# Stacking the keys of the first attention: selection matmuls and copies, or DMAs inside SBUF

**Profiler page.** The page is one execution under the profiler, slowest core; times in us unless marked ns, Lnnn a source line. Parts: engine busy times, 40 slices in busy tenths (PEclk is TensorE's granted clock), DMA queues, the critical chain, the costliest instruction groups (busy, mean ns, idle before and its releaser), DMA issues.

```text
span 769.1 us, 9895 instructions
## 1 busy us (share of the span) xinstructions
PE 665.0 (86%) x3944; PEld 423.8 (55%) x3944; DVE 487.8 (63%) x649; ACT 314.9 (41%) x459; POOL 216.9 (28%) x247
## 2 busy tenths in 40 slices
PE   4599797778968999999889999798978789899986
PEld 2234445556845556666456775344445467667754
DVE  2534968986666776677514355449689856666753
ACT  2213042132415765656644443240420335486651
POOL 1140773432102222211113351406733320121100
PEclk9799998979988999999979999999989799999999
DMA  9600000000010000000000013000000000000000
GB/s 336 269 0 1 1 0 1 1 0 2 1 61 1 3 2 2 3 2 2 2 1 1 1 56 123 0 1 0 1 1 0 1 1 1 0 4 3 17 16 28
DMA packets 4693, 18.18 MB, mean 24 GB/s; under 512 B 1188, under 2 KB 2726, under 8 KB 3496
## 3 DMA queue, kind: packets, MB, share of 16 engines
q1 hardware_dynamic: 4648, 17.55, 6.1%
HBM read 16.24 MB, written 1.05 MB: 22 GB/s over the span
## 4 chain that ended last, share of the span: by engine, by line
PE 62%; DVE 28%; ACT 5%; issue 3%; DMA 1%; SPq 0%; POOL 0%; DVEq 0%
PE PS L613 6%; PE PS L468 6%; PE PS L845 5%; PE PS L469 5%; DVE mx L1278 4%; DVE PS L1082 4%; PE PS L859 4%; PE PS L801 3%; PE PS L826 3%; PE PS L725 2%; PE PS L530 2%; PE PS L716 2%; PE PS L878 2%; PE PS L735 2%; DVE xm L1052 2%
## 5 line engine op out<-in xcount | busy, mean ns | idle before, releaser
L1278 DVE TENSOR_REDUCE mx<-PS 128x2 f32<-128x1024 f32 (+1 forms) x96 | 117.1, 1220 | 49.1 <-PE PS L801 35.5
L1566 ACT ACTIVATE probs<-PS 128x1024 f32<-128x1024 f32 x96 | 98.0, 1021 | 59.9 <-PE PS L826 59.7
L1778 POOL CAST mxs<-mx 128x8 fp32r<-128x8 f32 x32 | 6.1, 191 | 202.8 <-DVE mx L1278 202.8
L1708 POOL TENSOR_TENSOR xm<-xm,xaP 128x1024 f32<-128x1024 f32 x20 | 45.2, 2271 | 31.0 <-DVE xm L1052 31.0
L845 PE MATMUL PS<-probs,vp 128*32 128x256 f32 x768 | 52.9, 395 | 0.0
L587 PE MATMUL PS<-vhi,sel 128*128 128x512 f32 x64 | 38.4, 601 | 16.3 <-DVE xc L1097 4.9
L826 PE MATMUL PS<-qst,kst 64*128 64x256 f32 x384 | 41.2, 292 | 9.9 <-ACT probs L1566 8.7
L1082 DVE TENSOR_TENSOR PS<-PS,kS 128x512 f32<-128x512 f32 x64 | 43.5, 685 | 9.4 <-PE PS L590 9.3
L826 PEld LDWEIGHTS PS<-qst,kst 64*128 64x128 f32 x384 | 33.9, 189 | 17.6 <-ACT probs L1566 12.7
L1716 POOL TENSOR_TENSOR sq<-sq,rr 128x512 f32<-128x512 f32 x16 | 20.4, 1276 | 81.9 <-DVE sq L1097 81.9
L468 PE MATMUL PS<-xm,wr 128*128 128x512 f32 x72 | 38.8, 621 | 5.4 <-DVE xm L1052 4.5
(11 more groups left out here) (214 smaller groups left out, 1528.3 us busy)
## 6 DMA issues: line engine op xcount, KB each, us to landing
wa<-in_wa SPq DMA_DIRECT2D x1, 3328.0 KB, 23.5
wr<-in_w SPq DMA_DIRECT2D x3, 1024.0 KB, 4.9
xm<-in_sel SPq DMA_DIRECT2D x1, 1536.0 KB, 10.4
wr<-in_w SPq DMA_DIRECT2D x1, 1280.0 KB, 13.1
wa<-in_wa SPq DMA_DIRECT2D x1, 1280.0 KB, 7.7
wr<-in_w SPq DMA_DIRECT2D x1, 1152.0 KB, 5.2
X<-in_x SPq DMA_DIRECT2D x2, 512.0 KB, 5.3
C<-in_ctx SPq DMA_DIRECT2D x1, 1024.0 KB, 16.4
```

What stands on the lines that cost most here:

```text
L1278: v.tensor_reduce(out, got, AX_X, ALU.max).then_inc(s.max_ready, 1)
L1566: a(probs[:, G % 2, kk, t].rearrange("p e i q -> p e (i q)"), PS[:, 0:2, :], ACT.Exp)\
```

**Starting point.**

| | before |
|---|---|
| time, median of 3 (lowest to highest) | 772.1 us (771.15 to 772.38) |
| the profiled execution's own time | 771.07 us |
| its span | 769.1 us |
| mean granted TensorE clock | 0.949 |
| busy over the span: PE, DVE, ACT, POOL | 665.0, 487.8, 314.9, 216.9 us |
| 230 to 250 us: PE, DVE, ACT busy; granted clock | 16.17, 13.47, 10.04 us; 0.81 |
| 290 to 310 us: PE, DVE, ACT busy; granted clock | 19.10, 13.31, 11.57 us; 1.00 |
| the 1152 KB weight load, from issue to landing | 5.2 us |
| chain that ended last, by engine | PE 62%, DVE 28%, ACT 5%, issue 3% |

**Computes.**

```python
h = jnp.concatenate([x, latents], axis=1)
q = (latents @ q_w + q_b).reshape(b, k_len, NH, DH)
kv = (h @ kv_w + kv_b).reshape(b, p + k_len, NH, DH, 2)
kmat, v = (kv[..., 0], kv[..., 1])
attn = jnp.einsum('bkhd,bnhd->bhkn', q, kmat) / DH
attn = jnp.where(full_mask[:, None, None, :], attn, -jnp.inf)
attn = jax.nn.softmax(attn.astype(jnp.float32), axis=-1).astype(q.dtype)
attn_out = jnp.einsum('bhkn,bnhd->bkhd', attn, v).reshape(b, k_len, H)
```

**Patch.** The first attention's key stacks are written by eight DMAs a step on SyncE's queue, from `khi`, `klo` and `aug` straight into `kst`: six of 16 partitions by 4 KB, and two that write a mask row. The rows that meet the maxima are written once, for all four slots, by GpSimd. The columns of the key weights are permuted, so that the four heads of a group lie in the two chunks at partitions 32g to 32g+31; both chunks of the next batch element's keys are therefore rounded together, at the end of the last step of a batch element, and GpSimd makes both low parts then. The exponentials, one buffer before, are two named buffers, since `kst` has moved in memory between them. The key projections move within the steps. The second attention keeps the selection matmuls.

```diff
@@ -170,8 +170,9 @@
             klo = sb("klo", [P, CH, HT], F32R, stack=st)
             qhi = sb("qhi", [P, CH, SEQ], F32R, stack=st)
             qlo = sb("qlo", [P, CH, SEQ], F32R, stack=st)
+            kst = sb("kst", [P, SLOTS, PAIRS, HT], F32R, stack=st)
             qst = sb("qst", [P, SLOTS, PAIRS, SEQ], F32R, stack=st)
-            probs = sb("probs", [P, 2, 2, PAIRS, 2, 2, SEQ], stack=st)
+            probs0 = sb("probs0", [P, 2, PAIRS, 2, 2, SEQ], stack=st)
             probs_end = nc.sbuf_base
             aug = sb("aug", [P, BATCH, SEQ], stack=st)
             O = sb("O", [P, 2, GROUPS, SEQ], stack=st)
@@ -180,7 +181,8 @@
             Y = sb("Y", [P, PLANES, HT], stack=st)
             Y_end = nc.sbuf_base
             On = sb("On", [P, GROUPS, SEQ], stack=st)
-            kst = sb("kst", [P, SLOTS, PAIRS, HT], F32R, stack=st)
+            probs1 = sb("probs1", [P, 2, PAIRS, 2, 2, SEQ], stack=st)
+            probs = (probs0, probs1)
             mxs = sb("mxs", [P, 2, 2, 2, 2, PAIRS], F32R, stack=st)
             mrow = sb("mrow", [2 * GROUP, 2, SEQ], stack=st)
         PS = ctx_stack.enter_context(nc.psum_tensor("PS", [P, 8, 512], F32))
...
@@ -335,7 +338,7 @@
                 out += [("m", k - 2)]
             if k < ATT_STEPS:
                 if at == 0:
-                    out += {0: [("ks", k, 0)], 2: [("ks", k, 1), ("qs", k)]}.get(i, [])
+                    out += {2: [("qs", k)]}.get(i, [])
                 elif i == 0:
                     out += [("ks", k, 0), ("qs", k)]
             return out + fill(at, k, i)
...
@@ -368,6 +371,10 @@
             for use, end in zip(uses, ends):
                 ring[(at, *use)] = len(ring)
                 done[(at, *end)] = len(done)
+
+        def landed(k):
+
+            return stack_landed[k % 2], 16 * 8 * (k // 2 + 1)
         def turn(at, b, c):
@@ -436,7 +443,35 @@
                     sp.wait_ge(s.x_out, BATCH)
                     wcut = [0, WOFF["r"], WOFF["o"], WCOLS]
                     sp.dma_start(wr[:, 0:wcut[1]], d["w1"][:, 0:wcut[1]]).then_inc(s.ld_w1, 16)
+                def stack_keys(k):
+
+                    b, g = divmod(k, GROUPS)
+                    if g == 0:
+                        sp.wait_ge(s.klo_ready, turn(0, b, 1))
+                    if k == 0:
+                        sp.wait_ge(s.kst_set, 1)
+                        sp.wait_ge(s.aug_ready, 1)
+                    if k >= 2:
+                        sp.wait_ge(s.scores_ready, unit(0, k - 2, 0) + 1)
+                    if k >= SLOTS:
+                        sp.wait_ge(s.keyscores_ready, unit(0, k - SLOTS + 1, 0))
+                    signal, _ = landed(k)
+                    for e in range(2):
+                        src = slice(32 * g + HD * e, 32 * g + HD * (e + 1))
+                        for part, got in enumerate((khi, khi, klo)):
+                            row = 64 * e + HD * part
+                            sp.dma_start(kst[row:row + HD, k % SLOTS, :, :].bitcast(F32), got[src, :, :].bitcast(F32))\
+                              .then_inc(signal, 16)
+                        row = 64 * e + 48
+                        sp.dma_start(kst[row:row + 1, k % SLOTS, :, 0:SEQ].bitcast(F32),
+                                     aug[row:row + 1, b].unsqueeze(1).to_broadcast([1, PAIRS, SEQ])).then_inc(signal, 16)
+
+                if at == 0:
+                    for k in range(2):
+                        stack_keys(k)
                 for k in range(ATT_STEPS):
+                    if at == 0 and k + 2 < ATT_STEPS:
+                        stack_keys(k + 2)
                     wait_read(sp, at, "m", k)
                     for e in range(2):
...
@@ -761,16 +796,11 @@
                             pe.wait_ge(s.khi_ready, turn(at, b, chunk))
                             pe.wait_ge(s.klo_ready, turn(at, b, chunk))
                         bank = use("ks", k, t)
-                        if at == 0:
+                        for t in range(PAIRS):
                             t4 = (PAIRS * g + t) % 4
-                            mm(PS[:, bank, :], R("k_high", t4), khi[:, chunk, :], start=True, stop=False)
-                            last = mm(PS[:, bank, :], R("k_low", t4), klo[:, chunk, :], start=False, stop=True)
-                        else:
-                            for t in range(PAIRS):
-                                t4 = (PAIRS * g + t) % 4
-                                out = PS[:, bank, t * SEQ:(t + 1) * SEQ]
-                                mm(out, R("k_high", t4), khi[:, chunk, 0:SEQ], start=True, stop=False)
-                                last = mm(out, R("k_low", t4), klo[:, chunk, 0:SEQ], start=False, stop=True)
+                            out = PS[:, bank, t * SEQ:(t + 1) * SEQ]
+                            mm(out, R("k_high", t4), khi[:, chunk, 0:SEQ], start=True, stop=False)
+                            last = mm(out, R("k_low", t4), klo[:, chunk, 0:SEQ], start=False, stop=True)
                         last.then_inc(s.ring_ready, 1)
                     def query_stack(_):
...
@@ -891,8 +921,10 @@
                     piece = dict(m=maxima_to_rows, ks=key_stack, qs=query_stack, sum=sum_denominators,
                                  den=spread_denominators, o=output, q=project_q, k=project_k, v=project_v)
                     if 1 <= k <= ATT_STEPS:
-                        for t in range(PAIRS - at):
-                            emptied("ks", k - 1, t)
+                        if at == 0:
+                            pe.wait_ge(*landed(k - 1))
+                        else:
+                            emptied("ks", k - 1, 0)
                         emptied("qs", k - 1)
                     for i in range(KT):
                         query_score(i)
...
@@ -1255,13 +1287,8 @@
                     def key_stack(t):
                         bank, free = ready("ks", k, t)
-                        if at == 0:
-                            v.tensor_tensor(kst[:, k % SLOTS, t, 0:SEQ], PS[:, bank, 0:SEQ], aug[:, b], ALU.add)
-                            v.tensor_scalar(kst[:, k % SLOTS, t, SEQ:NK], PS[:, bank, SEQ:NK], K("key_aug", 0, 1), None,
-                                            ALU.add).then_inc(free, 1)
-                        else:
-                            v.tensor_tensor(kst[:, k % SLOTS, :, 0:SEQ], PS[:, bank, :].rearrange("p (t x) -> p t x", t=PAIRS),
-                                            aug[:, b].unsqueeze(1).to_broadcast([P, PAIRS, SEQ]), ALU.add).then_inc(free, 1)
+                        v.tensor_tensor(kst[:, k % SLOTS, :, 0:SEQ], PS[:, bank, :].rearrange("p (t x) -> p t x", t=PAIRS),
+                                        aug[:, b].unsqueeze(1).to_broadcast([P, PAIRS, SEQ]), ALU.add).then_inc(free, 1)
                     def maximum(u):
                         G = k - 1
...
@@ -1542,7 +1565,9 @@
                 def round_k(b, c):
                     wait_read(act, at, "k", b, c)
-                    if b > 0:
+                    if b > 0 and at == 0:
+                        act.wait_ge(*landed(GROUPS * b - 1))
+                    elif b > 0:
                         stacked(b - 1, c)
                     a(khi[:, c, 0:NK], kfull[:, c, 0:NK], ACT.Copy).then_inc(s.khi_ready, 1)
...
@@ -1602,12 +1627,11 @@
                         exponential(2)
                         keep_query_stack()
                         if has(at, k, "k"):
-                            b1, c = (b, 1) if g == 0 else (b + 1, 0)
-                            keep_k(b1, c)
-                            exponential(3)
-                            round_k(b1, c)
-                        else:
-                            exponential(3)
+                            keep_k(b + 1, g // 2)
+                        exponential(3)
+                        if g == 3 and has(at, k - 1, "k"):
+                            for c in range(CH):
+                                round_k(b + 1, c)
                         keep_pv()
                     else:
                         if g == 1 and has(at, k - 1, "q"):
...
@@ -1763,6 +1787,12 @@
                     pool.wait_ge(s.whi_ready, piece + 1)
                     gp.tensor_tensor(low, full, high.bitcast(F32), ALU.subtract).then_inc(s.wsplit_ready, 1)
+                if at == 0:
+                    pool.wait_ge(s.x_out, HB)
+                    for slot in range(SLOTS):
+                        last = gp.tensor_copy(kst[:, slot].rearrange("p t x -> p (t x)"),
+                                              K("key_aug", 0, 1).to_broadcast([P, PAIRS * HT]))
+                    last.then_inc(s.kst_set, 1)
                 for c in range(CH):
                     low_q(0, c)
                 for c in range(CH):
...
@@ -1779,7 +1809,10 @@
                         pool.wait_ge(s.mhi_ready, ATT_STEPS * at + k)
                         gp.tensor_tensor(mxs[:, slot, :, :, 1], m, mxs[:, slot, :, :, 0].bitcast(F32), ALU.subtract)\
                             .then_inc(s.mlo_ready, 1)
```

(28 more changed lines are left out.)

**Predicted.** TensorE was taken to set the pace in the first attention, above a 7.3 us loop of scores and maxima. The sum was 772.1 - 15 (steps) + 3 (start) + 4 (batch changes) = 764 us, range 757 to 772 us.

**After the run.** Change in run time: -0.43%.

The changed kernel takes 769.37 us (median of 20 runs, 764.65 to 771.01) where the kernel before takes 771.76 us (median of 20, 768.52 to 774.11) in the same comparison: a ratio of 0.9957, with a 95% interval of 0.994 to 0.9974. It is faster by 0.43%, about 2.4 to 3.3 us; forecast were 8 us. The profiled execution of each: spans of 769.1 and 767.7 us.

A forecast was written before the change was run, and what follows sets the result against it.

The forecast's parts named there:

- That TensorE sets the pace in the steady steps: First attention, 230 to 370 us: TensorE sets the pace; its score matmuls waited only 6.3 us in 145 us.
- 1.3 us less TensorE time a step, 1.2 us gained: Each step loses two selection-matmul pairs of 0.66 us on TensorE, 1.3 us; steps fall to about 7.9 us, gaining 1.2.
- All steps of about 9.2 us alike: First attention: a step now takes about 9.2 us and falls to about 7.9 us, still above the 7.3 us loop.
- some 7.3 us for the loop: Score, maximum, next score: about 0.55 us to the maximum's start and 1.22 us for it, some 7.3 us per step.
- 13 steps gain: First attention: 1.2 us gained in each of 13 steps, about 15 us in all.
- the way to a slower kernel: Stacks take 0.6 us per issue, 5 us to land; start loses 8 us, batch changes 4 each, clock falls: 777 us; slower 0.16.
- 3 us lost at the start: Attention's start: first stack lands near 226 us, where the first score ran at 221.69; about 3 us of this stays.
- the 2 us that the prediction took for the landing: Stack DMAs on SyncE's queue: after about 4 us to issue eight, an estimated 2 us to land.
- 4 us lost at three batch changes: At three batch changes GpSimd's low parts come last, stack and maxima land near 9 us: 1 to 1.5 us lost each.

**Why the gain was under half of the forecast.**

**The main cause.** (Step k of the attention stacks the keys of group k and computes the scores of group k-1. A step has four units, each one score and one maximum.) The kernel became faster, as forecast, but by 2.4 to 3.3 us and not by 8. In the steady part the change gains: steps 5 to 15 of the attention fell from 110.5 to 100.2 us. 7.3 of these 10.3 us were given back at the attention's beginning. 4.7 us went because the first stack's eight DMAs can't be issued until the masks are ready, take 5.0 us to issue and leave TensorE idle for 5.2 us. 2.6 us went in steps 1 to 4, in and ahead of which TensorE's clock was at half for some 30 us instead of 14. Most of these 2.6 us follow from the same gap: with the key rows of the first two stacks sent ahead of time the kernel took 764.5 us and steps 1 to 4 36.9 us; with the gap filled by matmuls that nobody reads, and nothing else changed, 766.3 and 36.8 us; unchanged, 769.4 and 38.9 us. But the four steps took 36.3 us before the change and were to become shorter. They did not in any of the runs. In the profiled executions of those that closed or filled the gap, or brought the old stacks back there, the four steps still had 14 to 24 us at half clock, in part on step 4, where TensorE has most to do.

The time goes with the clock in the changed kernel's own runs too: of its twenty, the six with a mean granted clock of 0.942 to 0.944 took 764.65 to 765.70 us, the fourteen with 0.931 to 0.938 took 767.5 to 771.0 us. Where in the kernel the six had their fuller clock is not known, as no trace of them is kept.

**That TensorE sets the pace in the steady steps: right.** In a step that holds the same work but for the four selection matmuls (step 10), TensorE is busy throughout both before and after, and the step fell from 10.42 to 9.54 us. Three of its four units are TensorE's alone; the first has come down from 2.31 to 1.89 us, and there the loop of scores and maxima has caught up with it.

**1.3 us less TensorE time a step, 1.2 us gained: mis-sized.** The step gained 0.88 us, 0.44 us a pair. The prediction took 0.66 us for each pair from the chain of waits. That is what the chain charges the step's second pair; the first, in steps 10 to 12, it charges only 0.46 to 0.48 us:

```profile
307.06 0.23 PE PS L766
307.29 0.23 PE PS L767
```

And of the second pair's 0.66 us not all was gained. TensorE's timeline in the third unit of step 10, before and after, shows it:

```profile
311.37 0.40 PE L826 MATMUL PS<-qst,kst 64*128 64x256 f32 x4
311.70 0.50 PE L766 MATMUL PS<-khi,sel 128*128 128x512 f32 x1
312.04 0.40 PE L767 MATMUL PS<-klo,sel 128*128 128x512 f32 x1
312.27 0.28 PE L785 MATMUL PS<-qhi,sel 128*128 128x256 f32 x1
312.39 0.28 PE L786 MATMUL PS<-qlo,sel 128*128 128x256 f32 x1
```

```profile
316.07 0.40 PE L856 MATMUL PS<-qst,kst 64*128 64x256 f32 x4
316.40 0.39 PE L815 MATMUL PS<-qhi,sel 128*128 128x256 f32 x1
316.62 0.28 PE L816 MATMUL PS<-qlo,sel 128*128 128x256 f32 x1
```

Before, the pair starts 0.33 us after the key scores, the query stack's first matmul at 0.90 us, and its second follows 0.12 us later. After, the query stack starts at 0.33 us, but its second matmul follows only 0.22 us later. The first small matmul after the key scores takes 0.39 us and not 0.28, and its successor starts 0.10 us later than it did behind the longer selection matmuls. Taking the pair away therefore brings 0.90 + 0.12 - 0.33 - 0.22 = 0.47 us here, not 0.66.

**All steps of about 9.2 us alike: this failed.** The mean was misread: steps 1 to 15 sum to 146.8 us before the change, 9.8 us each, and steps 5 to 15 alone have 10.0 us. And it hid two kinds of steps. Steps 5, 7 and 14 took 7.5 to 7.9 us and are now at 7.44 us, four turns of 1.86 us of score and maximum (the prediction had some 7.3 us for the loop), and could gain only 0.07 to 0.47 us. That this loop is their limit was shown by lengthening it: with 0.42 us of work more before each maximum they grew by 1.3 us each, while steps 9 and 10 grew by 0.3 us, all of it in their first unit. On the other side steps 9 and 13 gained 2.1 us each. There TensorE had been idle for 0.9 us of a step before, and no longer is. In step 9 the wait ended with the second of VectorE's multiplications into `On`, before and then after the change:

```profile
296.84 1.13 PE L716 MATMUL PS<-X,wa 128*128 128x256 f32 x4 [0.90 <-DVE On L1228]
```

```profile
302.51 1.03 PE L751 MATMUL PS<-X,wa 128*128 128x256 f32 x4
```

The small results of TensorE take three PSUM banks in turn. Before, this projection's turn was the bank that the second multiplication reads; with the key stack's turn gone it gets the bank of the first one, which is free in time. That is read from the traces and the kernels and was not tried by a run. Over steps 5 to 15 the mean gain is 0.94 us, and 0.85 us without the projection that step 12 lost to the time ahead of the first scores.

**13 steps gain: this failed most.** Steps 1 to 4 were to gain near 5 us and lost 2.6. Step 1 kept its length (8.61 and 8.63 us) because two things cancel: its third unit, which lost a pair of selection matmuls, fell from 2.73 to 2.12 us, and its first two, at full clock before and at half clock after, grew from 1.82 and 1.85 us to 2.18 and 2.12. Where TensorE's real work falls into a half-clock spell, it takes nearly twice as long (2.2 and 4.0 us for the same 20 matmuls of step 4): step 2 grew by 1.9 us and step 4 by 2.3 us, while step 3 shrank by 1.5. The prediction mentioned a lower clock only as the way to a slower kernel, and gave it no term in the sum.

**3 us lost at the start: right in kind, short in size.** The first scores came 4.7 us later. An issue took 0.58 to 0.61 us and not 0.36 to 0.61, since no stack DMA is as quick as the weight load's. Behind the last issue of the first stack it took 1.15 us to the first scores, 1.76 us from that issue's start. "DMA: Bandwidth & Descriptors" of the Trainium skill, section "Anatomy of one DMA — SWDGE (gpsimd) path", gives a fixed cost of about 2.0 us for a DMA that GpSimd issues. The trace here, of a DMA on SyncE's queue, is a little below it, and the 2 us that the prediction took for the landing were 0.2 to 0.9 us too long. The prediction expected 4.3 us of delay and that 1.3 us of it would be regained; none was.

**4 us lost at three batch changes, every fourth step, where the keys of the next batch element come late: this failed.** With the stack DMAs after the fourth left out, steps 5 to 15 took 100.1 us against 100.2, and no step, those after a batch change among them, became more than 0.03 us shorter. The low parts and the DMAs do come late (the stack that step 8 makes is issued from 3.0 to 8.0 us into it), but step 8 is one of the long ones, 10.4 us, and not 7.9.

In sum: forecast 15 - 3 - 4 = 8 us; measured 10.3 - 2.6 in the steps, 4.7 lost at the start and nothing at the batch changes, 3.0 us. The loss that was missed stood in the first four steps, and the batch changes' 4 us, which weren't lost, hid a part of it.

What stays open: why the clock falls again at step 4. Neither closing the gap, nor filling it, nor filling steps 1 and 2, nor the old stacks in steps 0 to 3 kept step 4 at full speed in its profiled execution; it took 10.5 to 11.8 us in all four, against 9.2 us before the change. Nor is it shown that taking the selection matmuls from steps 1 to 4 brings the low clock: with the gap closed these steps took 36.9 us without them, and with them, in the run with the old stacks, 38.0.

**What to carry to other kernels.**

Before a saving per step is multiplied by the number of steps, list the steps one by one: those that sit on another engine's loop gain next to nothing, and those in which the engine runs at half clock follow other numbers. A gap that a change opens on TensorE can cost more than its length, in clock, in the steps behind it; look at the granted clock of just that stretch, and ask on which busy step the half-clock spell falls. When DMAs take over work that an engine did, the first of them have nothing to hide behind: send what is ready ahead of time, and leave only what is late for the end.

**What the runs showed of the hardware.**

- An issue on SyncE's queue takes 0.36 us for the weight load over 128 partitions, 0.58 us for 16 partitions of 4 KB inside SBUF and 0.61 us for a mask row of 2 KB. The first stack's eight took 5.0 us to issue, and 1.15 us behind the last issue the first scores ran.
- Stack DMAs inside SBUF at 46 GB/s, a share of 0.26 of the DMA engines' time, slowed no step by a measurable amount (steps 5 to 15: 100.2 us with them, 100.1 us without; TensorE, VectorE and ScalarE busy for 95.01, 63.77 and 67.71 us with, 95.00, 63.76 and 67.80 without).
- TensorE's clock fell though no single gap was long: in the run with filled steps it fell behind 3.8 us in which the engine was busy for 1.90 us with no gap over 1.03 us, and in the kernel before it fell at 224 us behind 4 us in which it was busy for 2.02 us with no gap over 1.33 us. The spells at the attention's beginning lasted 3.4 to 20.5 us.
- Filling an idle gap of 5.2 us with matmuls that nobody reads shortened the four steps behind it by 2.1 us (38.9 to 36.8), though the first of them began no earlier.
- Removing a matmul of 512 columns between smaller ones together with its partner saved 0.47 us where the chain of waits had charged the two with 0.66 us: the next small matmul took 0.39 us instead of 0.28, and its successor followed 0.22 us later instead of 0.12.
